# Four graph layers on eight cores: layer 3's degree factor goes into the adjacency, and the last four graphs go in two pairs

**Profile.** One profiled execution on the slowest core, in us unless ns is written; L12 is line 12 of the kernel. 1 busy time (PEld: TensorE's weight loads), 2 busy tenths in 40 slices (PEclk: granted clock), 3 DMA queues, 4 the chain that ended last, 5 costly groups with the idle time before them and its releaser, 6 DMA issues. The chain is left out here.

```text
span 141.5 us, 2777 instructions; the slowest of 8 cores (139.4 to 141.5 us)
## 1 busy us (share of the span) xinstructions
PE 125.2 (88%) x829; PEld 109.9 (78%) x829; DVE 93.9 (66%) x332; ACT 82.5 (58%) x193; POOL 81.2 (57%) x158
## 2 busy tenths in 40 slices
PE   5998988989999999999999999999999999965400
PEld 4575575579998988899988899898889999953300
DVE  3205847995886966999832589475588847588660
ACT  3325368489764886842589673377684098174522
POOL 8260087118999895138992048835833892641742
PEclk9999959999999999999999999999999999999955
DMA  2999997000000000000000000000001001001002
GB/s 46 190 250 324 320 345 313 0 5 2 0 2 5 0 0 0 2 5 0 0 0 0 5 0 0 0 5 5 0 0 74 0 7 74 0 0 74 2 0 74
DMA packets 2610, 7.52 MB, mean 53 GB/s; under 512 B 546, under 2 KB 1059, under 8 KB 2083
## 3 DMA queue, kind: packets, MB, share of 16 engines
q1 hardware_dynamic: 2448, 7.34, 16.6%
q10 hardware_dynamic: 148, 0.02, 0.1%
HBM read 6.31 MB, written 1.05 MB: 52 GB/s over the span
## 5 line engine op out<-in xcount | busy, mean ns | idle before, releaser
L1228 POOL TENSOR_TENSOR rstd<-var,half 128x4 f32<-128x4 f32 (+2 forms) x22 | 19.1, 871 | 19.1 <-DVE var L913 18.4
L418 PE MATMUL ps_n<-h_hi,w_hi 128*128 128x256 f32 x72 | 20.9, 291 | 0.3 <-DVE h_lo L1004 0.3
L420 PE MATMUL ps_n<-h_hi,w_lo 128*128 128x256 f32 x72 | 20.2, 281 | 0.0
L419 PE MATMUL ps_n<-h_lo,w_hi 128*128 128x256 f32 x72 | 20.2, 280 | 0.0
L830 ACT ACTIVATE x<-res,shift,rstd 128x128 f32<-128x128 f32 x39 | 16.2, 488 | 5.6 <-POOL shift L1239 5.5
L418 PEld LDWEIGHTS ps_n<-h_hi,w_hi 128*128 128x128 f32 x72 | 13.6, 189 | 0.5 <-issue 0.5
L419 PEld LDWEIGHTS ps_n<-h_lo,w_hi 128*128 128x128 f32 x72 | 13.6, 188 | 0.1
L420 PEld LDWEIGHTS ps_n<-h_hi,w_lo 128*128 128x128 f32 x72 | 13.6, 189 | 0.0
L897 DVE BATCH_NORM_STATS2 stats<-res 128x6 f32<-128x128 f32 x48 | 10.7, 282 | 1.8 <-POOL res L1312 1.4
L425 PE MATMUL ps<-ones_tile 128*128 128x512 f32 x24 | 10.1, 546 | 1.4 <-DVE ones_tile L924 1.4
L418 PE MATMUL ps_r<-h_hi,w_hi 128*128 128x264 f32 x32 | 9.6, 300 | 0.0
(11 more groups left out here) (281 smaller groups left out, 404.4 us busy)
## 6 DMA issues: line engine op xcount, KB each, us to landing
inputs<-in_inputs SPq DMA_DIRECT2D x3, 1024.0 KB, 14.5
staging<-in_conv SPq DMA_DIRECT2D x1, 1152.0 KB, 11.8
out<-x SPq DMA_DIRECT2D x3, 256.0 KB, 2.1
staging<-in_gates SPq DMA_DIRECT2D x1, 576.0 KB, 12.4
inputs<-in_inputs SPq DMA_DIRECT2D x1, 512.0 KB, 5.9
inputs<-in_inputs SPq DMA_DIRECT2D x2, 256.0 KB, 8.4
matrices<-in_matrices SPq DMA_DIRECT2D x1, 256.0 KB, 8.4
out<-x SPq DMA_DIRECT2D x1, 128.0 KB, 1.7
```

Source lines behind the costliest of these rows:

```text
L418: pe.matmul(ps, wh, hi, start=start, stop=False)
L419: pe.matmul(ps, wh, lo, start=False, stop=False)
L420: return pe.matmul(ps, wl, hi, start=False, stop=stop)
L1228: pool.tensor_tensor(rstd[i][:, c], var[i][:, c], half[:, 0:b - a], ALU.pow).then_inc(s_rstd[i], 1)
```

**Starting point.**

| quantity | value |
|---|---|
| measured time, median of 2 | 143.13 us |
| profiled execution's own time | 143.52 us |
| its span (slowest core, core 3) | 141.5 us |
| spans of the 8 cores | 139.4 to 141.5 us |
| mean granted TensorE clock of the 8 cores | 0.931 to 0.960 |
| busy: PE, DVE, ACT, POOL | 88%, 66%, 58%, 57% of the span |
| last gate matmul of (14, 16) issued | 125.68 us |
| DVE bn_stats, 128x128, mean of one | 0.28 us |
| POOL rstd (root) for 2 graphs | 0.69 us |
| last out<-x store of 64 KB, issue to landing | 1.6 us |

**Computes.**

```python
x = _layernorm(x + _L0_gnn_ref(x, nodemask, adj, L0_gnn_W), axis=-1)   # attention weighted by adj
x = _layernorm(x + _L1_gnn_ref(x, adj, L1_gnn_weight, L1_gnn_bias), axis=-1)   # adj @ (x @ W) + b
x = _layernorm(x + _L2_gnn_ref(x, adj, ...), axis=-1)   # convolutions, message passing, a GRU-like gate
x = _layernorm(x + _L3_gnn_ref(x, adj, L3_gnn_W, L3_gnn_b), axis=-1)

def _L3_gnn_ref(node_features, adj_matrix, W, b):
    degree = jnp.sum(adj_matrix, axis=-1)
    d_inv_sqrt = jnp.power(degree, -0.5)
    d_inv_sqrt = jnp.where(jnp.isinf(d_inv_sqrt), 0.0, d_inv_sqrt)
    norm_adj = adj_matrix * d_inv_sqrt[:, :, None] * d_inv_sqrt[:, None, :]
    transformed = jnp.einsum('bnf,of->bno', node_features, W) + b
    output = jnp.einsum('bnm,bmo->bno', norm_adj, transformed)
    return jax.nn.relu(output)
```

**Modification.** The factor dm of layer 3 goes into the transposed adjacency, as a GpSimd product adjT_d = adjT * dm in place of bias3 and scale_bias3; lin3_d is then ps * rstd + b3. The last four graphs go as (12, 14) and (14, 16) in layer 3 as well. In the last pieces GpSimd computes only the roots: VectorE forms the one shift that ScalarE needs, and copies x3 of (14, 16) and x4 of (12, 14) and (14, 16). GpSimd computes the last subtraction of y(12, 14). TensorE multiplies a tile of ones 7 times ahead of turn_y(12, 14) and 6 times ahead of aggregate3(12, 14), into a bank that nobody reads.

```diff
@@ -28,8 +28,9 @@
 FRONT = [(0, 2), (2, 4), (4, 8), (8, 12), (12, 16)]
 BACK = [(0, 4), (4, 8), (8, 12), (12, 14), (14, 16)]
 LAST = BACK[-1]
-RELU_LAST = [12, 14, 15]
-THIRD = [(0, 4), (4, 8), (8, 12), (12, 14), (14, 15), (15, 16)]
+THIRD = BACK
+RELU_LAST = [12, 14]
+LAST_BY_POOL = 12
 TAPS = 17
 PAD = TAPS // 2
 PHASE = P // 2
@@ -173,8 +174,7 @@
         y = sb("y", [W])
 
         x3 = sb("x3", [W])
-        bias3_d = sb("bias3_d", [W])
-        scale3 = sb("scale3", [Q])
+        adjT_d = sb("adjT_d", [W])
         lin3_d = sb("lin3_d", [W])
         res3 = sb("res3", [W])
         x4 = sb("x4", [W])
@@ -209,11 +209,11 @@
 
         def turn_bank(a):
 
-            return {14: ps_1, 15: ps_r}.get(a, ps_3)
+            return ps_1 if a == 14 else ps_3
 
         def bank3(a):
 
-            return {12: ps_n, 14: ps_0, 15: ps_z}.get(a, ps_3)
+            return {12: ps_n, 14: ps_0}.get(a, ps_3)
 
         def mask_bank(g):
@@ -290,7 +292,7 @@
 
         def by_vector(i, a):
 
-            return a < Q if i < 2 else i == 3 and a == GRAPHS - 1
+            return a < Q if i < 2 else a >= (GRAPHS - Q if i == 3 else GRAPHS - 2)
 
         def shifts_to(i, q):
@@ -304,6 +306,13 @@
         def part(kind, a, b):
 
             return inputs[:, a // Q, kind, cols(a, b)]
+
+        def y_ready(eng, a, b):
+
+            if a == LAST_BY_POOL:
+                eng.wait_ge(s_y_pool, 1)
+            else:
+                eng.wait_ge(s_y, back(b) - (a > LAST_BY_POOL))
 
         def by_graph(ap, n=Q):
             return ap.rearrange("p (q n) -> p q n", q=n)
@@ -405,7 +414,7 @@
 
             for a, b in THIRD:
                 g = a // Q
-                sp.wait_ge(*((s_x4_last, 1) if by_vector(3, a) else (s_x4, b)))
+                sp.wait_ge(*((s_x4_last, b - (GRAPHS - Q)) if by_vector(3, a) else (s_x4, b)))
                 sp.nop(nofuse=True)
                 sp.dma_start(out_d[g * P:(g + 1) * P, cols(a, b)], x4[:, cols(a, b)]).then_inc(s_store, 16)
             sp.wait_ge(s_store, 16 * len(THIRD))
@@ -423,6 +432,11 @@
                 pe.wait_ge(s_ones_tile, 1)
                 for _ in range(count):
                     pe.matmul(ps_3[:, :], ones_tile[:, 0:P], ones_tile[:, :], start=True, stop=True)
+
+            def fill_late(count):
+                pe.wait_ge(s_gr, back(GRAPHS - 2))
+                for _ in range(count):
+                    pe.matmul(ps_r[:, :], ones_tile[:, 0:P], ones_tile[:, :], start=True, stop=True)
 
             def spread_mask(g):
@@ -632,7 +646,7 @@
 
                 if a == 0:
                     pe.wait_ge(s_w3c, 1)
-                pe.wait_ge(s_y, back(b))
+                y_ready(pe, a, b)
                 if a >= LAST[0]:
                     pe.wait_ge(s_gr, back(b) if a == LAST[0] else back(LAST[0]))
                 else:
@@ -657,8 +671,9 @@
             def aggregate3(a, b):
 
                 pe.wait_ge(s_lin3d, third(b))
+                pe.wait_ge(s_adjd, back(b))
                 for q in range(a, b):
-                    mm = pe.matmul(col(bank3(a), q), part(ADJT, q, q + 1), col(lin3_d, q), start=True, stop=True)
+                    mm = pe.matmul(col(bank3(a), q), col(adjT_d, q), col(lin3_d, q), start=True, stop=True)
                 mm.then_inc(s_out3ps, 1)
@@ -677,9 +692,9 @@
             gates_x(8, 12); weigh3(4, 8); conv1(3); gates_nmp(8, 12); gates_conv(8, 12); taps(3, 0, 4); message(3)
             aggregate3(4, 8); taps(3, 4, 8); turn_y(8, 12); taps(3, 8, 16); turn_v(3); taps(3, 16, 20); distance(3)
             taps(3, 20, 26); weigh3(8, 12); pass_messages(3); gates_x(12, 14); aggregate3(8, 12); gates_x(14, 16)
-            gates_nmp(12, 14); gates_conv(12, 14); gates_nmp(14, 16); gates_conv(14, 16); weigh3(12, 14); turn_y(12, 14)
-            turn_y(14, 15); turn_y(15, 16); weigh3(14, 15); weigh3(15, 16); aggregate3(12, 14); aggregate3(14, 15)
-            aggregate3(15, 16)
+            gates_nmp(12, 14); gates_conv(12, 14); gates_nmp(14, 16); gates_conv(14, 16); fill_late(7)
+            turn_y(12, 14); turn_y(14, 16); weigh3(12, 14); weigh3(14, 16); fill_late(6); aggregate3(12, 14)
+            aggregate3(14, 16)
 
         @block.scalar
         def _(act):
@@ -869,8 +884,7 @@
             gate_r(8, 12); shift_x2T(3); take_sum(3); gate_z(8, 12); gate_n(8, 12); norm3(0, 4); take_v(3); take_q(3)
             norm2(8, 12); take_near(3); relu_msg(3); norm3(4, 8); take_nmp(3); conv_high(3); take_gh(12, 14)
             take_gh(14, 16); gate_z(12, 14); gate_r(12, 14); gate_r(14, 16); gate_n(12, 14); gate_z(14, 16)
-            gate_n(14, 16); norm3(8, 12); norm2(12, 14); relu_last(12, 14); norm2(14, 15); relu_last(14, 15)
-            norm2(15, 16); relu_last(15, 16); norm3(12, 14); norm3(14, 15)
+            gate_n(14, 16); norm3(8, 12); norm2(12, 14); relu_last(12, 14); relu_last(14, 16)
 
         @block.vector
         def _(dve):
@@ -897,10 +911,9 @@
                     ins = dve.bn_stats(stats[i][:, slot(i, q), :], (col2 if i < 2 else col)(src, q))
                 ins.then_inc(s_stats[i], 1)
 
-            def moments(i, a, b):
+            def means(i, a, b):
 
                 lo = slot(i, a)
-                c = slice(lo, lo + b - a)
                 dve.wait_ge(s_stats[i], pieces_to(i, b))
                 free(dve, s_shift[i], shifts_to(i, b - slots(i)))
                 free(dve, s_rstd[i], pieces_to(i, b - slots(i)))
@@ -908,9 +921,17 @@
                 for q in range(lo, lo + b - a):
                     ins = dve.bn_aggr(mv[i][:, q, :], stats[i][:, q, :])
                 ins.then_inc(s_mv[i], 1)
+
+            def variances(i, a, b):
+
+                c = slice(slot(i, a), slot(i, a) + b - a)
                 dve.wait_ge(s_mv[i], pieces_to(i, b))
                 held()
                 dve.tensor_scalar(var[i][:, c], mv[i][:, c, 1], 4 * EPS if i == 2 else EPS, None, ALU.add).then_inc(s_var[i], 1)
+
+            def moments(i, a, b):
+                means(i, a, b)
+                variances(i, a, b)
 
             def apply(i, out, src, a, b, done):
@@ -1082,6 +1103,8 @@
                 c = cols(a, b)
                 dve.wait_ge(s_gn, back(b))
                 dve.scalar_tensor_tensor(out=gn[:, c], in0=gz[:, c], scalar=-1.0, in1=gn[:, c], op0=ALU.add, op1=ALU.mult).then_inc(s_ge, 1)
+                if a == LAST_BY_POOL:
+                    return
                 dve.wait_ge(s_ge, back(b))
                 dve.wait_ge(s_gd, back(b))
                 free(dve, s_lin3ps, third(b - Q))
@@ -1098,12 +1121,11 @@
             def scale_lin3(a, b):
 
                 dve.wait_ge(s_lin3ps, third(b))
-                dve.wait_ge(s_scale3, third(b))
-                dve.wait_ge(s_bias3d, back(b))
+                dve.wait_ge(s_rstd[2], third(b))
                 free(dve, s_out3ps, third(b - Q))
                 for q in range(a, b):
                     i = q % Q
-                    ins = dve.scalar_tensor_tensor(out=col(lin3_d, q), in0=col(bank3(a), q), scalar=scale3[:, i:i + 1], in1=col(bias3_d, q),
+                    ins = dve.scalar_tensor_tensor(out=col(lin3_d, q), in0=col(bank3(a), q), scalar=rstd[2][:, i:i + 1], in1=b3_row,
                                                    op0=ALU.mult, op1=ALU.add)
                 ins.then_inc(s_lin3d, 1)
@@ -1116,7 +1138,7 @@
                                          in1=per_graph(dm, a, b), op0=ALU.max, op1=ALU.mult).then_inc(s_relu3, 1)
 
             def residual3(a, b):
-                dve.wait_ge(s_x3, b)
+                dve.wait_ge(*((s_x3_last, 2) if by_vector(2, a) else (s_x3, b)))
                 if a in RELU_LAST:
                     dve.wait_ge(s_relu_last, RELU_LAST.index(a) + 1)
                     for q in range(a, b):
@@ -1126,6 +1148,17 @@
                     return
                 dve.wait_ge(s_relu3, third(b) - sum(x < a for x in RELU_LAST))
                 dve.tensor_tensor(res3[:, cols(a, b)], res3[:, cols(a, b)], x3[:, cols(a, b)], ALU.add).then_inc(s_res3, 1)
+
+            def shift_mean(i, a, b):
+
+                c = slice(slot(i, a), slot(i, a) + b - a)
+                dve.wait_ge(s_mv[i], pieces_to(i, b))
+                dve.wait_ge(s_rstd[i], pieces_to(i, b))
+                dve.scalar_tensor_tensor(out=shift[i][:, c], in0=mv[i][:, c, 0], scalar=-1.0, in1=rstd[i][:, c],
+                                         op0=ALU.mult, op1=ALU.mult).then_inc(s_shift[i], 1)
+
+            def norm2(a, b):
+                apply(2, x3, turn_bank(a), a, b, s_x3_last)
 
             def moments3(a, b):
                 dve.wait_ge(s_res3, third(b))
@@ -1153,10 +1186,10 @@
             moments(2, 8, 12); conv_odd(3); moments3(4, 8); moments(3, 4, 8); near_neighbours(3); scale_lin3(8, 12)
             conv_even(3); low_nmp(3); conv_low(3); relu3(8, 12); moments3(8, 12); moments(3, 8, 12); keep(12, 14)
             reset_gate(12, 14); reset_gate(14, 16); update(12, 14); keep(14, 16); update(14, 16); moments2(12, 14)
```

(56 more changed lines are left out.)

**Effect.** Faster: a run takes 1.2% less time than it did.

The changed kernel takes 141.71 us (median of 26 runs) against 143.31 us for the kernel before (25 runs on the same chip): ratio 0.9876, 95% interval 0.9846 to 0.9907. It is faster by 1.2%, 1.8 us by the ratio.

What follows compares the result with a forecast made beforehand. The prediction took one dependent chain after TensorE's last gate product (issued at 125.68 us), not a full engine, as the bound. The last copy 1.5 us earlier, less perhaps 0.1 for the store, gave 141.6 us, range 140.7 to 142.6.

Steps and rivals of the forecast that it cites:

- The last store: End of the kernel: the final store is 128 KB instead of 64, which may give 0.1 us back.
- Up to 126 us nothing was to change: Before the tail: scaled adjacency costs GpSimd what the scaled bias cost, 1.19 us for two pairs, and is ready long before its product.
- GpSimd's y of graphs 12 and 13: Tail, layer 2: GpSimd takes y(12,14) at about 0.6 us instead of 0.43, so VectorE finishes y(14,16) without queueing for it.
- The variance of (12, 14): Tail, VectorE: its work now stands ahead of the statistics of 14 and 15, so it comes about 0.4 us earlier than 129.94.
- The places in the chain: Tail: lin3(12,14) at 130.9 us instead of 131.31, lin3(14,16) ending at 132.3 instead of 133.59, residual3(12,14) at 133.0 instead of 133.51.
- The last normalisation: Behind the residual: two roots back to back, four x4 copies on VectorE; last copy near 137.9 us instead of 139.39, 1.5 us.
- The 13 filling products: TensorE's gap: little effect either way; clock full at 2.4 GHz, filling takes about 1.6 us of a 1.9 us wait.
- The way to end slower: Before y's transposes: seven filling products at 1.2 GHz hold them until 129.0 us, GpSimd's y also late; about 143.9 us.

**Why the prediction was right, and what in it was wrong.**

The forecast was 141.6 us (140.7 to 142.6) and a gain of about 1.5 us; measured were 141.71 us and a ratio of 0.9876 (0.9846 to 0.9907), which is 1.8 us.

**The main cause.** The time fell because the dependent chain between the last gate product and the last copy of x4, the kernel's output, became 2.0 us shorter: 13.43 to 13.57 us before, 11.45 to 11.46 us after, on all 8 cores of the profiled executions. Up to the last gate product nothing moved (it ends at 125.96 us before and at 125.95 after, on the core that ends last). The last store, of 128 KB instead of 64, gives a little back: from the last copy to the end of the span 2.11 us before and 2.29 after on that core, 2.14 and 2.23 in the mean of the 8, near the 0.1 us that was forecast. Many executions agree with the profiled ones: among the faster of the two groups of runs the slowest core's span had a median of 141.5 us before (15 runs) and 139.5 after (17).

No single part makes the gain. Put into the kernel before by itself, the pair (14, 16) in layer 3, with the variance of (12, 14) ahead of its statistics, takes 0.80 us from this stretch on the best core (12.63), and the degree factor in the adjacency 0.38 (13.05). Taken out of the changed kernel by itself, VectorE's new order of the last means and variances costs 0.34 us (11.80), GpSimd without shifts, together with the copies that went to VectorE, 0.26 (11.72), and GpSimd's y 0.19 (11.65). These five add up to 1.97 us, and the whole is also 1.97 (13.43 less 11.46). That is no proof, since two parts were put in and three taken out, and how GpSimd's y earns its 0.19 us is not known. In times, neither of the two parts put in alone made the kernel faster: ratio 1.0035 (0.9991 to 1.0079) for the pair, 0.9993 (0.9939 to 1.0046) for the factor. With the pair alone put in, the stretch was up to 0.51 us longer than 12.63 on cores where TensorE ran the last adjacency products at 1.2 GHz.

**Up to 126 us nothing was to change.** Right: scaling two pairs of the adjacency took 1.19 us, as the scaled bias had.

**GpSimd's y of graphs 12 and 13 was to let VectorE finish the other y sooner.** Wrong. This step counted GpSimd's subtraction at 0.6 us and VectorE's work beside it at the old 0.42. GpSimd took 0.84 us, and the gn of VectorE that ran beside it 0.95; with y back on VectorE the same gn took 0.42 again. The last y ended at 128.74 us instead of 128.67 before, no earlier at all. The variance of (12, 14) still came 0.31 us earlier, where 0.4 was forecast, because only its own statistics were left ahead of it: with the pair alone put in, and no y on GpSimd, it came 0.30 us earlier as well.

**The places in the chain.** Right nearly to the tenth up to the adjacency product: VectorE's lin3(12, 14), the operand of that product, at 130.89 us (forecast 130.9), the end of lin3(14, 16) at 132.39 (132.3), the residual at 132.95 (133.0).

**The last normalisation.** Right in kind, mis-sized: the last copy was put at 137.9 us and ended at 137.41, so the chain shrank by 1.98 us and not by 1.5. The forecast counted the roots back to back and the copies on VectorE, and had no term for VectorE's new order, in which the mean of (12, 14) stands ahead of the other pair's statistics. In that order the first variance of layer 3 ended at 135.18 us, and the two roots ran from 135.26 to 136.70 without a gap. With the old order alone put back, the roots began 0.34 us later after the last gate product and the stretch was 0.34 us longer. This could account for most of the 0.49 us by which the forecast missed; where the rest lies is not shown. The time came out nearer than the chain: 143.13 less 1.5 plus 0.1 for the store would be 141.7 us, as measured, although the chain had shrunk by 0.5 more. The kernel before took 143.31 us in the comparison and not 143.13, and in single executions of the changed kernel the time exceeded the slowest core's span by 1.8 to 2.6 us, so the closeness to a tenth is in part luck.

**The 13 filling products were to add little, as the clock was full in the gap.** Right in its sum: without them the kernel took 141.59 us, ratio 0.9865 (0.9823 to 0.9907). The reason given was half wrong. "The clock falls only in the last matmuls" holds on the core that ended last and not on all. On core 2 of the kernel before, the windows (stretch, busy of PE, PEld, DVE, ACT, POOL, granted clock, DMA share, GB/s) show 1.2 GHz from 129 us on:

```profile
129.00:131.00 2.00, 0.46 (x3) 0.16 (x1) 1.36 (x9) 0.00 (x0) 1.05 (x3) 0.50 0.40 139
131.00:134.00 3.00, 2.34 (x8) 1.86 (x8) 1.77 (x7) 1.93 (x6) 2.31 (x9) 0.50 0.01 3
```

Cores 5 and 7 had the same, and four adjacency matmuls took 1.22 us there instead of 0.71. With the filling the clock was 1.00 on all 8 cores from 127 to 134 us; without it three cores fell early and their stretch was 11.82 us instead of 11.45. These three had reached the last gate product 0.9 to 1.5 us before the slowest core, so in this execution it cost no time.

**The way to end slower** (seven filling products at 1.2 GHz holding y's transposes until 129.0 us) did not come about: the clock was 1.00, the seven took 1.78 us (1.6 was forecast) from 125.79 and ended at 127.57, and y was ready at 128.00.

**What to carry to other kernels.**

In a tail that no engine fills, measure each core from one fixed event to the last instruction: here this stretch repeated to a few hundredths of a microsecond between cores at the same clock, while times of the slowest core varied by one per cent, and it priced parts of 0.2 us. Walk the chain with the order of each engine's list in hand: an operand that comes sooner gains nothing while its consumer stands behind other work (with the factor alone put in, the first lin3 began 5.45 us after the last gate product, and 5.35 before), and one mean put ahead of a pair of statistics gained 0.34 us. Read the clock of all cores before saying that it is full.

**What the runs showed of the hardware.**

- VectorE and GpSimd held each other up in one place where both read two tiles of SBUF. GpSimd's y, 128x256, took 0.84 us, where its products of the adjacency, of the same size, took 0.60 each; VectorE's gn took 0.95 us beside it and 0.42 alone. The starts and ends fit turns: y began at 127.16 us and lost 0.24 us, and VectorE's operation before gn ended at 127.41, 0.25 us after y's start; y ended at 128.00 and gn 0.28 us after it. The Trainium skill, SBUF — State Buffer, section "SBUF: two separate sides", says that a VectorE operation with two SBUF inputs and a GpSimd operation that reads SBUF want the same pair of ports, and that the one that starts first keeps it for the whole instruction while the other is blocked. By that rule each engine would wait out the other's running operation, and these starts and ends agree, though the 0.28 us of gn behind y's end are less than its 0.42 alone.
- TensorE's clock in the same place of the program differs from core to core: in the kernel before, cores 2, 5 and 7 had 0.50 from 129 us while cores 3 and 4 had 1.00 up to 133. Four fp32 matmuls of 128x128 took 0.71 us at 2.4 GHz and 1.22 at 1.2.
- Two roots of GpSimd (128x2, power -0.5) took 1.44 us one behind the other, and with minus_mean and shift, 0.19 and 0.20 us of busy time, between them the second started 0.47 us after the first had ended: the two small operations and about 0.1 us of waits.
